# One-hot matrices of a graph network: two-tensor VectorE operations instead of tensor_scalar

### Which function is being tuned?

```python
x = _layernorm(x + _L0_gnn_ref(x, edge_index, ...))        # attention layer
# _L1_gnn_ref, n = 50000:
deg = segment_sum(ones, dst, n)
inv_deg = (1.0 / maximum(deg, 1.0))[:, None]
for l in range(3):
    m = relu(concatenate([x[dst], x[src]], axis=-1) @ psi_w[l] + psi_b[l])
    agg = segment_sum(m, dst, n) * inv_deg
    x = relu(concatenate([x, agg], axis=-1) @ phi_w[l] + phi_b[l]) + x
# then x @ dp_w + dp_b, a residual and a last layer norm
```

### Which lines change?

`to_slot` is made by comparing the slots' node numbers (128 partitions x 512) with the partition's own number. The kernel before passes that number as the scalar of a tensor_scalar; after the change it is the second tensor of a tensor_tensor, the one column broadcast along the 512 columns. `to_node` is made block by block (128 x 128): a row of numbers is compared with the slot's node number and multiplied by the inverse degree. Before, both are scalars of a tensor_scalar; after, the second is the second tensor of a scalar_tensor_tensor, again a broadcast column. Waits, order and buffers stay.

```diff
             wait(dve, used, i.n(base - 1))
-            nc.vector.tensor_scalar(to_slot[:, i.slot(2), :], dl_b[:, i.slot(3), :], iota_col[:, 0:1], None,
+            nc.vector.tensor_tensor(to_slot[:, i.slot(2), :], dl_b[:, i.slot(3), :], iota_col[:, 0:1].broadcast_to([WIN, BS]),
                                     ALU.is_equal).then_inc(made, 1)
...
                     for b in range(K):
-                        last = v.tensor_scalar(to_node[:, j.slot(2), b, :], iota_row[:], dloc_c[:, bass.ds(j.n(0, K) + b, 1)],
-                                               invdeg_c[:, bass.ds(j.n(0, K) + b, 1)], ALU.is_equal, ALU.mult)
+                        last = v.scalar_tensor_tensor(to_node[:, j.slot(2), b, :], iota_row[:], dloc_c[:, bass.ds(j.n(0, K) + b, 1)],
+                                                      invdeg_c[:, bass.ds(j.n(0, K) + b, 1)].broadcast_to([SLOTS, WIN]), ALU.is_equal, ALU.mult)
                     last.then_inc(g_node1h, 1)
```

### What did one profiled run look like?

One profiled execution on the slowest core, in us unless ns is written; L12 is line 12 of the kernel. 1 busy time (PEld: TensorE's weight loads), 2 busy tenths in 40 slices (PEclk: granted clock), 3 DMA queues, 4 the chain that ended last, 5 costly groups with the idle time before them and its releaser, 6 DMA issues.

```text
span 3034.4 us, 70091 instructions
## 1 busy us (share of the span) xinstructions
PE 2843.5 (94%) x18353; PEld 2296.5 (76%) x18353; DVE 2222.4 (73%) x5843; ACT 1722.6 (57%) x3463; POOL 1886.9 (62%) x1901
## 2 busy tenths in 40 slices
PE   5759999999999988999999989999999899999998
PEld 4657766767677757888888878888888777777776
DVE  5248887878888855666666656666666699999998
ACT  2437877778788863444444434444444366666666
POOL 1057654545555207777777767777777677777775
PEclk9979999999999998999999999999999999999999
DMA  8975655555555427787888768878788688788886
GB/s 264 374 227 158 174 156 157 163 149 166 158 163 162 125 73 207 227 233 227 232 232 234 217 192 236 235 226 232 227 233 230 180 219 219 218 219 218 219 218 168
DMA packets 552626, 619.50 MB, mean 204 GB/s; under 512 B 70802, under 2 KB 445128, under 8 KB 552370
## 3 DMA queue, kind: packets, MB, share of 16 engines
q1 hardware_dynamic: 438808, 467.67, 51.7%
q0 software_dynamic: 61936, 124.72, 17.0%
q10 hardware_dynamic: 51744, 25.70, 2.8%
HBM read 411.58 MB, written 206.21 MB: 204 GB/s over the span
## 4 chain that ended last, share of the span: by engine, by line
PE 43%; POOL 31%; issue 15%; DMA 5%; ACT 3%; DVE 1%; POOLq 1%; SPq 1%; ACTq 0%; DVEq 0%
POOL rows_b L1383 30%; DMA hs_table<-hs_out 4%; PE bank L984 4%; PE bank L1486 4%; PE bank L1494 3%; PE bank L1478 3%; PE bank L1003 3%; PE bank L995 3%; PE bank L1009 3%; PE bank L1013 3%; PE bank L1501 3%; PE bank L1502 3%; PE bank L985 3%; PE bank L989 3%; PE bank L1510 3%
## 5 line engine op out<-in xcount | busy, mean ns | idle before, releaser
L1383 POOL DMA_INDIRECT rows_b<-y_table,idx_b x1416 | 1403.2, 991 | 589.7 <-issue 402.9
L966 POOL DMA_INDIRECT frows_b<-hs_table,fidx_b x472 | 474.1, 1004 | 484.7 <-DVE fpre_b L1161 242.7
L1605 DVE TENSOR_TENSOR pre_b<-bank,rows_b 128x512 f32<-128x512 f32 x354 | 243.0, 686 | 282.0 <-issue 177.7
L1543 ACT COPY agg_b<-bank 128x424 f32<-128x424 f32 x354 | 182.6, 516 | 401.6 <-PE bank L1494 395.1
L1478 PE MATMUL bank<-psi_dst_s,xt_b 128*128 128x128 f32 x2832 | 380.5, 278 | 30.3 <-DMA xt_b<-xT 15.2
L1486 PE MATMUL bank<-z_b,to_slot 128*128 128x128 f32 x2832 | 386.8, 280 | 23.6 <-DVE pre_b L1605 22.6
L1599 DVE TENSOR_SCALAR to_node<-iota_row,dloc_c,invdeg_c 128x128 f32<-128x128 f32 x1416 | 397.8, 356 | 0.0
L1494 PE MATMUL bank<-to_node,m_b 128*128 128x128 f32 x2832 | 375.1, 275 | 2.2 <-ACT m_b L1551 2.2
L1478 PEld LDWEIGHTS bank<-psi_dst_s,xt_b 128*128 128x128 f32 x2832 | 350.1, 194 | 33.0 <-issue 27.7
L1486 PEld LDWEIGHTS bank<-z_b,to_slot 128*128 128x128 f32 x2832 | 346.3, 193 | 35.3 <-issue 27.5
L1551 ACT ACTIVATE m_b<-pre_b 128x512 f32<-128x512 f32 x354 | 222.1, 627 | 261.2 <-DVE pre_b L1605 259.7
(11 more groups left out here) (157 smaller groups left out, 4644.5 us busy)
## 6 DMA issues: line engine op xcount, KB each, us to landing
dl_b<-dloc_d SPq DMA_DIRECT2D x354, 256.0 KB
xt_b<-xT SPq DMA_DIRECT2D x354, 212.0 KB
xT<-xnew_b SPq DMA_DIRECT2D x236, 212.0 KB
y_table<-yrow_b SPq DMA_DIRECT2D x236, 192.0 KB
fdl_b<-dloc_d SPq DMA_DIRECT2D x118, 256.0 KB, 3.8
xt_in<-in_xT SPq DMA_DIRECT2D x98, 256.0 KB, 5.1
hs_table<-hs_out ACTq DMA_DIRECT2D x98, 256.0 KB, 6.8
fx_b<-in_xT SPq DMA_DIRECT2D x118, 212.0 KB, 3.0
```

The costliest lines, as they stand in the source:

```text
L966: nc.gpsimd.indirect_dma_start(frows_b[:, i.slot(AHEAD), k, :], None, hs_table, bass.IndirectOffsetOnAxis(ap=fidx_b[:, i.slot(AHEAD), k:k ...
L1383: nc.gpsimd.indirect_dma_start(rows_b[:, i.slot(UNROLL), k, :], None, table, bass.IndirectOffsetOnAxis(ap=idx_b[:, i.slot(UNROLL), k:k + 1 ...
L1605: v.tensor_tensor(pre_b[:, j.slot(2), :], wide[1][:, 0:K * D], rows_b[:, j.slot(UNROLL), :, :].rearrange("p k d -> p (k d)"), ALU.add).the ...
```

### How fast was the old version?

| what | before |
|---|---|
| time, median of 3 runs | 3034.48 us (3033.2 to 3034.9) |
| the profiled execution | 3036.34 us |
| its span in the profile | 3034.4 us |
| TensorE matmul, busy | 2843.5 us (94%) |
| VectorE, busy | 2222.4 us (73%) |
| GpSimd, busy | 1886.9 us (62%) |
| ScalarE, busy | 1722.6 us (57%) |
| `to_node`, VectorE, 1416 operations | 397.8 us, 356 ns each |
| `to_slot`, VectorE, 354 operations | 175.7 us, 496 ns each |
| gathers of the three layers, GpSimd, 1416 | 1403.2 us, 991 ns each |

### What happened to the run time?

The edit cost 2.2% of the run time.

The kernel with the change takes 3102.62 us (median of 6 runs, 3100.22 to 3108.52) against 3036.11 us (6 runs of the kernel before beside them): a ratio of 1.0221, 95% interval 1.0209 to 1.0234. That is 66.5 us slower, where 29.5 us were forecast.

The account below looks back on a forecast made before the run. It took VectorE to bound the last layer, gathers and TensorE the first two. 3034.5 + 29.5 (last layer) + 2 (first two) = 3066 us; it predicted 3064 us, range 3050 to 3078, slower 0.87.

Parts of the forecast that it names:

- the last layer and its size: Last layer: VectorE sets the pace, so its added 0.25 us in each of 118 batches all counts, 29.5 us.
- The new lengths: VectorE's changed operations, per batch: slot matrix plus 0.20 us, four node matrices plus 0.02 to 0.10 us.
- VectorE off the path: First two layers: gathers and TensorE set the pace, so VectorE's longer operations cost only about 2 us.
- VectorE has 200 us free: First two layers: VectorE idle for over 200 of 600 us, the ground for counting only about 2 us.
- the sign of the effect on GpSimd: First two layers: if single-input operations hold GpSimd back, the change shortens gathers by 0.1 to 0.15 us per batch.
- way to the other side: First two layers: gathers shorten in 236 batches, minus 32 us, total about 3032 us; faster was given 0.06.
- The row that was held against the idea: Profile row: a gather beside the four node matrices takes 0.94 us, hardly disturbed; cited against shorter gathers.

### Why was the prediction wrong?

**The main cause.** With the change the kernel took 3102.6 us instead of 3036.1 us. Some 39 us of that are GpSimd's gathers in the first two layers: a gather that is due while VectorE works a two-tensor operation with both tensors in SBUF waits until that operation is nearly over, and the gathers pace these layers (each starts 0.30 to 0.32 us after the one before it has ended, never later). The tensor_scalar of the kernel before held them in the same way, but the two-tensor slot matrix lasts 0.20 us longer. The gathers' waiting (what the 472 of a layer took over 0.941 us each) grew by 18.0 and 21.3 us in the two layers, and the layers by 17.9 and 21.2 us. With one input of the two operations moved to PSUM in these two layers, and their length unchanged (680 ns for the slot matrix), the kernel took 3041.9 us: the two layers fell from 635.9 and 638.5 us to 607.2 and 608.8 us. The other 27 us are VectorE's length in the last layer, where one batch takes it 5.61 us instead of 5.38 us and it waits for no gather.

**Right: the last layer and its size.** The prediction had VectorE as the pacer of the last layer, with 0.25 us more per batch and 118 x 0.25 = 29.5 us. Measured were 27.1 us, and one batch went from 5.38 to 5.61 us. The gathers' waiting grew in that layer too, by 27.6 us, but it is not what lengthened it: VectorE waited for no gather there, and in two other kernels the last layer grew without it. Adding 0.20 us to VectorE per batch in another way, with `z_b` written by four operations instead of one, made the last layer 24.7 us longer while the gathers waited 5.5 us less; with the slot matrix alone changed it grew by 21.6 us with 3.7 us more waiting. The new lengths were also right: 0.20 us more for the slot matrix, next to nothing for the four node matrices.

**Wrong: "VectorE off the path" in the first two layers, about 2 us.** They took 39.1 us more. As far as VectorE's length goes the step held: with `z_b` written by four operations these layers became 3.8 and 3.4 us shorter, not longer. What failed is the step from "VectorE has 200 us free" to "its operations cost nothing here". An engine off the path can still stand in the way of the engine on it. The prediction itself named the gathers as what bounds these layers, and then did not ask what two operands from SBUF do to a gather. (Its sum gives 3066 us and its forecast is 3064 us, without a reason for the difference; nothing hangs on these 2 us.)

**Wrong: the sign of the effect on GpSimd.** The prediction's way to the other side was that tensor_scalar holds the gathers back and the change frees them, 32 us the other way. Half of that is so: a gather that started during the slot matrix's tensor_scalar took 1.08 us on average (186 of them), not 0.94. But the two-tensor form keeps more of them (271) and for longer, 1.24 us, because it lasts 0.20 us longer and a held gather waits until it is nearly over: in both kernels it took longer by what was left of the operation less 0.12 to 0.14 us. With one input of the two operations in PSUM, gathers that started during them took 0.95 us, and the first two layers ran 10.8 and 8.5 us faster than before the change: 19 us in all, where the prediction had 32. The row that was held against the idea, a gather of 0.94 us beside the four node matrices, was misread: that gather started at 2402.72, 0.06 us before the first node matrix at 2402.78. What counts is what runs when the gather starts. The trace of the kernel before had the sign in it, in the last layer (all engines):

```profile
2406.41 0.59 DVE L1619 TENSOR_TENSOR xnew_b<-relu_b,xt_b 128x424 f32<-128x424 f32 x1
...
2406.46 1.36 POOL L1383 DMA_INDIRECT rows_b<-y_table,idx_b  x1 [0.30 <-issue]
```

Here a two-tensor operation with both inputs in SBUF already stretched a gather by 0.42 us, with 0.54 us of it left. Beside `z_b` and `pre_b`, two-tensor as well but with an input in PSUM, gathers took 0.94 us on average. The change made two more operations of the first kind.

The Trainium skill states this rule in "SBUF — State Buffer", section "SBUF: two separate sides": VectorE in a two-port mode, or with two SBUF inputs against a GpSimd operation that reads SBUF, takes a port pair that it shares with GpSimd, exclusively and for the whole operation. By that, and by the gathers of 0.94, 1.08 and 1.24 us, the trace agrees for VectorE as the holder. The same section says that whichever starts first keeps the pair for its whole instruction; for a gather as the holder the trace differs, and decides. In the last layer before, a gather ran from 2401.47 to 2402.42, and the slot matrix that started under it at 2401.78 took 0.48 us, its usual time:

```profile
2401.47 0.95 POOL L1383 DMA_INDIRECT rows_b<-y_table,idx_b  x1 [0.30 <-issue]
2401.78 0.48 DVE L1391 TENSOR_SCALAR to_slot<-dl_b,iota_col 128x512 f32<-128x512 f32 x1
```

A tensor_scalar slot matrix that started 0.55 to 0.70 us into a gather was held, though for a part of the gather only: 49 of 50 took 0.50 to 0.64 us. The two-tensor slot matrix took 0.68 to 0.69 us there, its usual time (49 of them).

**What is not told apart.** Why a gather needs VectorE out of the way only in its first moments was not tried. Nor was the last layer run with an input of the two operations in PSUM, since every PSUM bank is in use by TensorE there. That its 27 us are VectorE's length rests on VectorE's waits and on the two kernels that grew without the gathers' waiting; how much that layer would keep without any hold on its gathers is open.

### What carries over to other kernels?

Before an operation of VectorE gets a second tensor from SBUF, even a broadcast column, or gets longer with all its inputs there, look at what GpSimd does at that time: where indirect gathers set the pace, the operation costs the part of its length that a due gather has to wait, however idle VectorE is. Sort the records of the pacing engine by what the other engine was doing when each began; the mean alone (991 ns before) hides that undisturbed gathers take 0.94 us and disturbed ones up to 1.40 us. If a second operand is needed, a place in a spare PSUM bank for one of the two removed the wait here: with it the first two layers ran 10.8 and 8.5 us faster than before the change.

### What did the runs show of the hardware that was not expected?

- A gather is held, with few exceptions, only if VectorE's operation already runs when it starts: of the gathers that took over 1.00 us, 340 of 345 before and all 549 after started during `to_slot`, `to_node` or `xnew_b`. It is then longer by what is left of that operation less 0.12 to 0.14 us (0.41 us with 0.53 us left, 0.24 with 0.37). An operation that starts under a running gather does not stop it: the gather at 2401.47 in the trace before took 0.95 us, with a slot matrix that started 0.31 us into it. The other way round there is a small price: the 92 tensor_scalar slot matrices that started within the first 0.5 us of a gather took 0.48 to 0.49 us, those that started 0.55 to 0.70 us into it up to 0.64 us, and the two-tensor form paid no such price (0.68 to 0.69 us).
- The second tensor cost the 128-column operation hardly any length: 346 ns as scalar_tensor_tensor and 356 ns as tensor_scalar with two scalar columns, 1.13 and 1.10 us for four in a row. At 512 columns it cost 0.19 us (686 against 496 ns). Even so, with the node matrices alone changed the first two layers grew by 4.1 and 3.5 us, as the gathers' waiting did (4.0 and 3.1 us); and of the gathers that started during the node matrices 95 of 272 took over 0.02 us longer before the change and 176 of 233 after it. Why the same length holds more of them was not tried.
- Moving only a single broadcast column to PSUM was enough to free the gathers, although the 512-column operand stayed in SBUF.
